# Attention values in a Walsh basis with a column of ones, and quads scaled two at a time

## The edit

The value weights are turned into a Walsh basis of 32 columns per head at the start (five stages of sums and differences on VectorE). The first column, the mean, which the layer norm would take out, is left out of the copied values, and ones stand there. One product per quad then gives 31 outputs and the sum. VectorE spreads the sums over each head's 32 partitions with a shuffle, two quads at a time; ScalarE inverts them and VectorE scales them two quads at a time; GpSimd weights the second quad and adds. Squares and variances are taken in the Walsh basis, and TensorE expands the heads back before the norm, which reads them from PSUM. Several slots change.

```diff
-    average = np.kron(np.eye(128 // VH), np.full((VH, VH), 1.0 / VH)).astype(np.float32)
+    walsh = np.ones((1, 1))
+    while len(walsh) < VH:
+        walsh = np.block([[walsh, walsh], [walsh, -walsh]])
+    walsh[:, 0] = 0
+    average = np.kron(np.eye(128 // VH), np.full((VH, VH), 1.0 / VH ** 2) * (np.arange(VH) > 0)[:, None]).astype(np.float32)
+    expand = np.kron(np.eye(128 // VH), walsh.T / VH).astype(np.float32)
...
-                chain.link(nc.vector.tensor_reduce(WM8[:], heads, AX.X, ALU.add))
-                nc.vector.scalar_tensor_tensor(out=heads, in0=WM8[:].unsqueeze(2).broadcast_to([128, 8, VH]), scalar=-1.0 / VH,
-                                               in1=heads, op0=ALU.mult, op1=ALU.add).then_inc(values_centered, 1)
+                for n in range(5):
+                    step = VH >> (n + 1)
+                    src, dst = ((WV[:], WF[:, 512:768]), (WF[:, 512:768], WV[:]))[n % 2]
...
+                    nc.vector.tensor_tensor(dst[:, 0], src[:, 0], src[:, 1], ALU.add).then_inc(values_turned, 1)
+                    nc.vector.tensor_tensor(dst[:, 1], src[:, 0], src[:, 1], ALU.subtract).then_inc(values_turned, 1)
...
-            SLOT = {"turn second half": 1, "queries": 2, "keys": 1, "values": 6, "variances": 10, "turn first half": 10,
-                    "output": 15, "inverse 2": 0, "queries copied": 3, "keys copied": 2, "inverse 3": 3, "second half copied": 1,
-                    "values copied": 6, "squares": 8, "inverse 0": 7, "rstd": 10, "first half copied": 11,
-                    "inverse 1": 12, "scale 2": 2, "queries second": 5, "keys second": 4, "scale 3": 6,
-                    "split first half": 8, "scale 0": 9, "head norm": 11, "scale 1": 14, "residual": 15}
+            SLOT = {"turn second half": 1, "keys": 2, "queries": 3, "values": 7, "variances": 8, "expansion": 10, "turn first half": 11,
+                    "output": 15, "second half copied": 1, "keys copied": 3, "queries copied": 4, "keys second": 5, "queries second": 6,
+                    "values copied": 7, "inverse 1": 3, "squares": 7, "rstd": 8, "inverse 0": 11, "first half copied": 12,
+                    "spread 1": 2, "scale 1": 5, "split first half": 8, "spread 0": 10, "head norm": 11, "scale 0": 13, "residual": 15}
...
+                def expand_heads(t):
+
+                    pe.wait_ge(act_chain2, t.n + 1)
+                    for g in range(2):
+                        mm = nc.tensor.matmul(PS[:, 6, NTP * g:NTP * g + NTP], expand[:], O[:, g, :], start=True, stop=True)
+                    mm.then_inc(expanded, 1)
...
-                        w = V[t.p][0:rows, j, VH * head:VH * head + VH] if half == 0 else ones[0:rows, :]
-                        mm = nc.tensor.matmul(PS[32 * c:32 * c + 32, 4 + q % 2, NTP * half:NTP * half + NTP], w, EX[q % 2][0:rows, c, j, :], start=(j == 0), stop=(j == 1))
...
+                    for j, rows in enumerate((TP, LAST)):
+                        for c in range(4):
+                            head = 4 * (q // 2) + c
+                            mm = nc.tensor.matmul(PS[32 * c:32 * c + 32, 4 + q // 2, NTP * (q % 2):NTP * (q % 2) + NTP],
+                                                  V[t.p][0:rows, j, VH * head:VH * head + VH], EX[q % 2][0:rows, c, j, :], start=(j == 0), stop=(j == 1))
+                    mm.then_inc(quad_done, 1)
...
-                        if s % 2:
-                            for piece in (s % 4 - 1, s % 4):
-                                if s >= 4:
-                                    values(b, s // 4 - 1, piece)
-                                elif tail:
-                                    values(b.next(-1), 3, piece)
+                        if s % 4 == 1:
+                            if s >= 4:
+                                values(b, s // 4 - 1)
+                            elif tail:
+                                values(b.next(-1), 3)
+                        if s == SLOT["expansion"] and tail:
+                            expand_heads(b.next(-1))
...
-                def inverse(t, q):
-                    act.wait_ge(quad_done, t.n * 4 + (q + 1))
-                    after(act, quad_scaled, t.n * 4 + (q - 1))
-                    chain2.at = t.n * 4 + q
-                    chain2.link(nc.scalar.activation(IN[q % 2][:], PS[:, 4 + q % 2, NTP:2 * NTP], ACT.Ln))
-                    nc.scalar.activation(IN[q % 2][:], IN[q % 2][:], ACT.Exp, scale=-1.0).then_inc(inv_ready, 1)
+                def inverse(t, g):
+                    act.wait_ge(sums_spread, t.n * 2 + (g + 1))
+                    chain2.at = t.n * 2 + g
+                    chain2.link(nc.scalar.activation(IN[g][:], IN[g][:], ACT.Ln))
+                    nc.scalar.activation(IN[g][:], IN[g][:], ACT.Exp, scale=-1.0).then_inc(inv_ready, 1)
...
+                def spread_sums(t, g):
+                    wait_apart(vec, quad_done, t.n * 4 + (2 * g + 2), sums_passed)
+                    nc.vector.stream_shuffle(IN[g][:].rearrange("p q t -> p (q t)"), PS[:, 4 + g, :], [0] * 32).then_inc(sums_spread, 1)
+
+                def scale_pair(t, g):
+                    vec.wait_ge(inv_ready, t.n * 2 + (g + 1))
+
+                    after(vec, heads_out, t.n * 2 + (g - 1))
+                    nc.vector.tensor_tensor(AH[:, g], PS[:, 4 + g, :].rearrange("p (q t) -> p q t", q=2), IN[g][:], ALU.mult).then_inc(pair_scaled, 1)
...
-                    nc.gpsimd.tensor_tensor(O[:, g, :], AH[:, 2 * g, :], AH[:, 2 * g + 1, :], ALU.add).then_inc(heads_out, 1)
+                    wait_apart(pool, pair_scaled, t.n * 2 + (g + 1), pool_passed)
+
+                    nc.gpsimd.tensor_scalar(AH[:, g, 1], AH[:, g, 1], LS[:, 5:6], None, ALU.mult).then_inc(second_weighted, 1)
+                    pool.wait_ge(second_weighted, t.n * 2 + (g + 1))
+
+                    after(pool, expanded, t.n)
+                    nc.gpsimd.tensor_tensor(O[:, g, :], AH[:, g, 0], AH[:, g, 1], ALU.add).then_inc(heads_out, 1)
```

More of the change, by code:

```diff
@@ L147, in shape_constants @@
     route[:, EARLIER4:EARLIER4 + ME * ME] = np.tril(np.ones((ME, ME)), -1).ravel()
-    return {"c_route": route, "c_ident": np.eye(128, dtype=np.float32), "c_taps": quad, "c_shift": shift, "c_dft": dft, "c_average": average}
+    return {"c_route": route, "c_ident": np.eye(128, dtype=np.float32), "c_taps": quad, "c_shift": shift, "c_dft": dft, "c_average": average,
+            "c_expand": expand}
 def build_tower(nc, x, k64, wout, bout, bg, lq1, lk1, lq2, lk2, ln_gamma, ln_beta,
@@ L154, in build_tower @@
                 m_sb1, m_sw2, m_sb2, m_sw3, m_sb3, m_eb1, m_ew2, m_eb2, m_ew3, m_eb3, m_gb,
-                c_ident, c_taps, c_shift, c_dft, c_average, c_route, out):
+                c_ident, c_taps, c_shift, c_dft, c_average, c_expand, c_route, out):
     NQKVG = 4 * 256
@@ L192, in build_tower @@
         average = sb("average", [128, 128])
+        expand = sb("expand", [128, 128])
         bias = sb("bias", [128, 8])
@@ L235, in build_tower @@
         scoresT_done = sem("scoresT_done"); exps_ready = sem("exps_ready")
-        quad_done = sem("quad_done"); inv_ready = sem("inv_ready"); quad_scaled = sem("quad_scaled")
+        quad_done = sem("quad_done"); sums_spread = sem("sums_spread"); inv_ready = sem("inv_ready"); pair_scaled = sem("pair_scaled")
         heads_out = sem("heads_out");
-        squares_taken = sem("squares_taken"); var_done = sem("var_done"); hrstd_ready = sem("hrstd_ready")
+        squares_taken = sem("squares_taken"); var_done = sem("var_done"); expanded = sem("expanded"); second_weighted = sem("second_weighted"); hrstd_ready = sem("hrstd_ready")
         head_normed = sem("head_normed"); gated = sem("gated"); wout_done = sem("wout_done")
@@ L257, in build_tower @@
             XS = sa("XS", [128, TILES, 3 * D], BF16)
-            WM8 = sa("WM8", [128, 8])
-            values_centered = sem("values_centered"); weights_first = sem("weights_first")
+            WV = sa("WV", [128, 256])
+            values_turned = sem("values_turned"); weights_first = sem("weights_first")
             block = one.enter_context(nc.Block("front"))
@@ L277, in _ @@
                     sp.dma_start(WF[half:half + 64, :], k64).then_inc(weights_in, 16)
+                    sp.dma_start(WV[half:half + 64, :], k64[:, 512:768]).then_inc(weights_in, 16)
                 sp.dma_start(WO[:], wout.rearrange("(g p) n -> p g n", g=2)).then_inc(small_in, 16)
@@ L291, in _ @@
                 act.dma_start(average[:], c_average).then_inc(consts_in, 16)
+                act.dma_start(expand[:], c_expand).then_inc(consts_in, 16)
                 act.dma_start(BG[:], bg.rearrange("(g p) -> p g", g=2), allow_slow_non_contiguous=True).then_inc(small_in, 16)
@@ L298, in _ @@
                     nc.scalar.copy(SW[:, 4 * k:4 * k + 4, :], PS[:, k, :].rearrange("p (q t) -> p q t", q=4)).then_inc(windows_copied, 1)
-                act.wait_ge(values_centered, 1)
+                act.wait_ge(values_turned, 10)
```

(104 more changed lines are left out.)

## The computation

```python
# b = 16 signals, n = 255 tokens, 8 heads, two softmaxes per head, values of 32 numbers
dots = jnp.einsum('bhid,bhjd->bhij', q, k)             # 16 score matrices per signal
attn = jax.nn.softmax(dots, axis=-1).reshape(b, H, 2, n, n)
attn = attn[:, :, 0] - lam * attn[:, :, 1]
out = jnp.einsum('bhij,bhjd->bhid', attn, v)
mu, var = jnp.mean(out, -1, keepdims=True), jnp.var(out, -1, keepdims=True)
out = (out - mu) * jax.lax.rsqrt(var + LN_EPS) * ln_gamma + ln_beta
out = out * (1.0 - LAMBDA_INIT)
gates = x @ Wg + bg                                     # out laid out as (b, n, 256)
return (out * jax.nn.sigmoid(gates)) @ Wout + bout
```

## The kernel as it stood

| what | value |
|---|---|
| median of 3 runs (lowest to highest) | 712.02 us (711.03 to 716.91) |
| the profiled execution's own time, its span | 713.36 us, 711.5 us |
| busy over the span: PE, DVE, ACT, POOL | 553.7, 465.9, 453.9, 158.8 us |
| attention, 260 to 320 us: PE, DVE, ACT, POOL busy | 58.09, 43.54, 47.36, 15.40 of 60 us |
| granted TensorE clock, 260 to 320 us | 1.00 |
| maxima of a score matrix (DVE), exponentials of one (ACT) | 684 ns, 592 ns |
| inverse of a quad's sums (ACT): logarithm, exponential | 399 ns, 417 ns |
| join of two quads (POOL) | 729 ns |
| splitting subtraction of keys or queries (POOL) | 1160 ns |

### Profiler output for the unedited kernel

The page is one execution under the profiler, slowest core; times in us unless marked ns, Lnnn a source line. Parts: engine busy times, 40 slices in busy tenths (PEclk is TensorE's granted clock), DMA queues, the critical chain, the costliest instruction groups (busy, mean ns, idle before and its releaser), DMA issues. The chain is left out here.

```text
span 711.5 us, 15718 instructions
## 1 busy us (share of the span) xinstructions
PE 553.7 (78%) x5111; PEld 353.7 (50%) x5111; DVE 465.9 (65%) x966; ACT 453.9 (64%) x984; POOL 158.8 (22%) x160
## 2 busy tenths in 40 slices
PE   4506768998999999999999995458800876988996
PEld 2404334555555655555555553436600544756664
DVE  0697547875677767677776742774597677856354
ACT  1767745886778887777887774627622344664563
POOL 0403014453123333212323040300075011200000
PEclk9857979999999999999999998568955898999998
DMA  8000624343444434344343300100012321100000
GB/s 130 0 0 9 193 68 134 95 119 88 109 134 111 112 109 114 90 134 128 95 124 99 91 2 1 28 0 1 0 31 47 87 48 34 27 9 11 12 11 15
DMA packets 63606, 47.19 MB, mean 66 GB/s; under 512 B 29063, under 2 KB 57170, under 8 KB 63442
## 3 DMA queue, kind: packets, MB, share of 16 engines
q1 hardware_dynamic: 62314, 46.20, 25.6%
q10 hardware_dynamic: 1256, 0.53, 0.4%
HBM read 30.59 MB, written 15.72 MB: 65 GB/s over the span
## 5 line engine op out<-in xcount | busy, mean ns | idle before, releaser
L932 DVE TENSOR_REDUCE NM<-PS 128x2 f32<-128x510 f32 x256 | 169.1, 684 | 94.0 <-PE PS L709 92.3
L847 ACT ACTIVATE EX<-PS 128x512 f32<-128x512 f32 x256 | 148.2, 592 | 67.4 <-PE PS L718 65.0
L718 PE MATMUL PS<-QS,KS 99*128 99x256 bf16 x512 | 100.0, 278 | 15.8 <-DMA QS<-MT 14.8
L709 PE MATMUL PS<-KS,QS 96*128 96x255 bf16 x512 | 99.4, 276 | 3.0 <-DVE NM L932 2.9
L718 PEld LDWEIGHTS PS<-QS,KS 99*128 99x128 bf16 x512 | 38.3, 98 | 76.0 <-issue 45.2
L733 PE MATMUL PS<-EX,ones 128*32 128x256 f32 (+1 forms) x1024 | 69.5, 389 | 0.0
L733 PE MATMUL PS<-EX,V 128*32 128x256 f32 (+1 forms) x1024 | 69.3, 388 | 0.0
L557 POOL TENSOR_TENSOR QR<-QR,QP 128x512 f32<-128x512 f32 x28 | 32.5, 1160 | 109.9 <-ACT QR L807 109.6
L709 PEld LDWEIGHTS PS<-KS,QS 96*128 96x128 bf16 x512 | 47.8, 99 | 16.2 <-DVE NM L932 8.2
L1031 POOL TENSOR_TENSOR O<-AH 128x256 f32<-128x256 f32 x32 | 23.3, 729 | 142.4 <-DVE AH L953 142.3
L733 PEld LDWEIGHTS PS<-EX,V 128*32 128x32 f32 (+1 forms) x1024 | 27.4, 110 | 24.3 <-issue 13.1
(11 more groups left out here) (300 smaller groups left out, 1112.1 us busy)
## 6 DMA issues: line engine op xcount, KB each, us to landing
parts_scratch<-QP SPq DMA_DIRECT2D x32, 384.0 KB, 3.0
QS<-parts_scratch SPq DMA_DIRECT2D x32, 192.0 KB, 3.2
KS<-parts_scratch SPq DMA_DIRECT2D x32, 192.0 KB, 3.3
QS<-parts_scratch SPq DMA_DIRECT2D x32, 128.0 KB, 2.9
KS<-parts_scratch SPq DMA_DIRECT2D x32, 128.0 KB, 3.1
QS<-parts_scratch SPq DMA_DIRECT2D x32, 64.0 KB, 2.9
KS<-parts_scratch SPq DMA_DIRECT2D x32, 64.0 KB, 3.0
QS<-MT SPq DMA_DIRECT2D x96, 4.0 KB
```

The source lines that it names most:

```text
L709: mm = nc.tensor.matmul(PS[:, s % 2, NTP * j:NTP * j + NT], QS[t.p][0:STACK, s, TP * j:TP * j + TP], KS[t.p][0:STACK, s, 0:NT], start=True ...
L718: mm = nc.tensor.matmul(PS[:, 2 + s % 2, NTP * j:NTP * j + NTP], KS[t.p][:, ORDER[s], TP * j:TP * j + TP], QS[t.p][:, ORDER[s], :], start= ...
L847: nc.scalar.activation(EX[s // 4 % 2][:, s % 4].rearrange("p j t -> p (j t)"), PS[:, 2 + s % 2, :], ACT.Exp).then_inc(exps_ready, 1)
L932: nc.vector.tensor_reduce(NM[:, s, :], PS[:, s % 2, :].rearrange("p (j k) -> p j k", j=2)[:, :, 0:NT], AX.X, ALU.max, negate=True).then_in ...
```

## Measured

The edit cost 12.7% of the run time.

The kernel with the change takes 805.18 us (median of four; 802.51 to 806.73) against 711.52 us before (now also of four): it is 94 us slower. The single runs together give a ratio of 1.127, with a 95% interval of 1.121 to 1.133.

What follows compares the result with a forecast made beforehand. The prediction took a 20.99 us loop through key and query parts, writes, loads and rows of maxima to bound each signal. It summed 712 + 14 (loop) - 4 (last signals) + 1 (start) = 723 us, 8 in 10 between 698 and 742.

Steps and rivals of the forecast that it cites:

- The wait was forecast: Squares at slot 7, join behind the third parts on GpSimd: ScalarE, and TensorE at the variances, wait some 2 us.
- The failed step: End of a signal in the attention loop: TensorE's remaining work ends near 22.2 us; 1 us more per signal, fourteen times, 14 us.
- The terms for the start and the last signals: Outside the loop: the start costs about 1 us; the last signals, without such a loop, give back about 4 us.
- What the removed value calls are worth: TensorE in the attention loop: four of eight value calls less, one expansion more, 3.3 us per signal, nearly none gained.
- a loop of 20.99 us: First transposed scores to third parts, 8.24 us, then writes, loads and rows of maxima to next scores, 12.75 us: the period.
- the wait of 1.4 us per signal: Head of a signal: TensorE waits for the rows of maxima, 17.6 us over about twelve signals.
- The term for the later keys and queries: ScalarE ahead of the third parts: copies and second parts one slot later, behind the paired inverse, 0.8 us.
- the added work: Rival in the follow-ups: shuffle, expansion and longer output chain set the period, so reordering changes little; no chance given.

## Afterwards

### Why the prediction was wrong

**The main cause.** The forecast was 723 us; the kernel took 805.18 us. The change puts ScalarE's squares of the joined heads one slot earlier and TensorE's variances two slots earlier in their orders, but what the squares read, GpSimd's join, comes no earlier. Before, the variances began 14.16 us after the update of the residual (269.95 to 284.11), without a wait. After, they begin 14.48 us after it (286.63 to 301.11), though TensorE could have begun them 3.7 us sooner. So it stands still 3.7 us in every signal, with the remaining slots still to come, and in the 6 us that follow its granted clock is 0.51. From the variances to the next update it takes 12.38 us instead of 6.95 us (284.11 to 291.06). Of these 5.4 us the clock is 2.8 us: with the wait filled by 30 matmuls that nobody reads, the clock stayed at 1.00, the stretch took 9.61 us, and the kernel took 764.14 us, so that 41 of the 94 us were gone. The other 2.7 us are work and waits that now lie behind the variances, at full clock: two more slots of scores, the expansion of about 1 us, one value call fewer, and small waits for maxima and exponentials. No run takes these apart.

**The wait was forecast, but taken too small.** The prediction named the place: squares at slot 7, a join behind the third parts of the queries and keys, and ScalarE and TensorE waiting some 2 us. ScalarE waited 2.23 us. TensorE waited 3.72 us: it reaches the variances 0.7 us before ScalarE is done with an exponential and a copy of the values, and the squares themselves take 0.63 us behind the join. GpSimd's new weighting of the second quad, taken as 0.7 us like the addition, takes 0.92 us. With the wait filled and that weighting left out as well, the kernel took 748.12 us instead of 764.14 us: 16 us less. VectorE had carried the same weighting in its scaling of a quad for 60 ns more (474 ns with it, 414 ns without).

**The failed step is the price of that wait.** The prediction put the end of TensorE's remaining work near 22.2 us, charged 1 us per signal, fourteen times, 14 us in all, and gave no price to what comes behind a wait. The period became 27.3 us, and the twelve distances between updates from the first one on grew by 72.4 us together. With the wait filled by unread matmuls they grew by 38.0 us, and signals that kept a clock of 1.00 took 24.0 us, 3 us over the old 21.05 us. So the half clock is 34 us of the 72.4 us, and even without these the loop costs more than twice what was charged. The page before shows stretches with a lower clock outside the loop, but the sum had no term for one. The Trainium skill, "TensorE: Matmul & The Clock Gate", section "HAM oscillation — how this bites in real kernels", describes a like case, a matmul loop that waits for a transfer in every pass: the clock gate closes in each wait, and every pass starts at the lower clock. The trace agrees, with 0.51 after the wait and 1.00 once it is filled.

**The terms for the start and the last signals failed too.** The start was to cost 1 us, and the last signals, which have no such loop, were to give back 4 us. The first scores came 2.0 us later (99.51 instead of 97.50 us) and the first update 8.7 us later. The last three distances grew by 9.7 us; in the second of them the granted clock was 0.61, where it was 1.00 before. No run shows the 4 us, and none takes these 18 us apart.

**What the removed value calls are worth was right.** The prediction expected nearly none of the 3.3 us per signal back, since a loop of 20.99 us, through the splitting of keys and queries, their writes and loads, and the rows of maxima, held the period. Its proof was weaker than it looked: 8.24 and 12.75 us run from GpSimd's third parts of one signal to those of the next, and any two like events lie one period apart. And the wait of 1.4 us per signal added the rows of TensorE's matmuls to those of its weight loads, which tell of the same waits: idle were 1.91 of 60 us, some 0.7 us per signal. But the kernel before, with half of its value calls left out, confirms the loop: signals that kept a clock of 1.00 took 21.0 and 21.1 us. It also shows what the prediction missed there: the freed time became waiting, 1.7 us a signal, the clock fell in eight signals of twelve (22.3 to 23.7 us), and the whole took 723.61 us against 714.09 us. In the kernel with the change this loop no longer held the period: the queue was done with the loads and took up the rows of maxima only when ScalarE had copied them.

**The term for the later keys and queries was right in size, but not its worth.** The prediction let the later copies of keys and queries delay the third parts by 0.8 us. These begin 1.0 us later after the first scores (9.27 instead of 8.24 us), and 2.3 us later in every second signal, whose clock is low at its head. But putting keys and queries back into their old slots, with the wait filled, gave only 2 us in all (762.01 us against 764.14 us, inside the intervals): the third parts came only 0.25 us earlier, for the second parts then stand behind the paired inverse on ScalarE.

**Rivals.** That the added work (shuffle, expansion, paired operations) sets the time by itself is refuted for half of the loss: the same work with squares, variances, expansion and norm in later slots took 759.57 us, 46 us less, and with the join ahead of the third parts 783.23 us. In both TensorE met another wait (2.0 us for the output, 2.8 us for the rows of maxima) and lost clock there, at 0.56 and 0.54. The other half is not shown to be the added work; with the wait filled and the weighting left out 36 us remain over the kernel before. Whether some order of the new work would beat that kernel stays open; none that was tried did.

### What to carry to other kernels

When a change moves a consumer forward in an engine's order, look at when its input is ready, not at its slot: the producer's chain, here GpSimd's, decides, and an instruction added to it can count in full, as the weighting did here. Before TensorE work is taken away, find the loop that holds the period; if it runs elsewhere, the removed work becomes waiting. On TensorE a wait can, but need not, cost more than its length: price the stretch behind it at half clock as a second case, and test it by filling the wait with matmuls that nobody reads.

### What the runs showed of the hardware

- After TensorE had stood idle for 3.7 us its granted clock was 0.51 for 6.0 us although it was then busy throughout; with the join ahead of the third parts, 2.83 us of waiting was followed by 3.7 us at 0.54. With the 3.7 us filled by matmuls it stayed at 1.00.
- The length of a wait alone did not decide. With half of the value calls, a wait of 1.69 us was followed by 3.4 us at 0.52, and waits of 1.75 and 1.68 us at the same place in the next signals by none of this. With the change, a wait of 0.93 us in every second signal was followed by 2.9 us at 0.50, and one of 0.84 us in the signals between was not.
- GpSimd's multiplication of one 128x256 float32 array by a scalar per partition took 921 ns, longer than its addition of two such arrays, 722 ns (means of the rows below, after). The distances agree: the addition started 1.00 us after the multiplication (298.58 to 299.58), and ScalarE's squares 0.76 us after the addition. The Trainium skill, "GPSIMD Engine Reference", section 4.1 "Engine selection", calls operations with one input roughly line-rate there and those with two about twice as slow as VectorE; here the one-input operation was the slower of the two, and the measurement decides.

```profile
L1042 POOL TENSOR_SCALAR AH<-AH,LS 128x256 f32<-128x256 f32 x13 | 12.0, 921 | 84.7 <-DVE AH L965 84.7
L1046 POOL TENSOR_TENSOR O<-AH 128x256 f32<-128x256 f32 x12 | 8.7, 722 | 1.0
```
